# The second attention unrolled, with queries projected already transposed

### Which function is being tuned?

```python
q = (h @ Wq).reshape(B, S, NH, HD)     # NH = 32, HD = 128, S = 256, B = 4
k = (h @ Wk).reshape(B, S, KVH, HD)    # KVH = 4
v = (h @ Wv).reshape(B, S, KVH, HD)
q = _rope(q, pos)                      # halves: x1*cos - x2*sin, x1*sin + x2*cos
k = _rope(k, pos)
k = jnp.repeat(k, rep, axis=2)
v = jnp.repeat(v, rep, axis=2)
scores = jnp.einsum('bqhd,bkhd->bhqk', q, k) / jnp.sqrt(jnp.float32(HD))
scores = jnp.where(causal[None, None], scores, jnp.float32(-1000000000.0))
attn = jax.nn.softmax(scores, axis=-1)
o = jnp.einsum('bhqk,bkhd->bqhd', attn, v).reshape(B, S, NH * HD) @ Wo
x = resid + o                          # then a mixture of 32 experts, top 8
```

### What was edited?

The loops of the second attention are unrolled. Queries are projected with the weights as the stationary operand, so that they come out with the head's elements on the partitions and the tokens along the row; the transposes of the queries go. The rotary tables for queries are transposed once at the start of the kernel. The two halves of a head now lie on different partitions, so they are exchanged by two DMAs for each pair; GpSimd multiplies the exchanged rows by the sine table and adds, and VectorE's cosine product reads the projection from PSUM. GpSimd scales the probabilities. The causal mask is written by one wide matmul that opens each score bank, instead of one behind each block. Keys are transposed behind the values product. Keys and values have buffers of their own, and a bank apart from the queries'.

```diff
     def pe_scores(self, pe, it, p, P):
...
+            nc.tensor.matmul(self.diagonals(h), m.ident16[:], self.mask_twice(), start=True, stop=False,
+                             skip_group_check=True)
             for t in range(NTT):
                 lo, width = t * PART, (t + 1) * PART
-                out = m.s_ps[:, h, lo:lo + width]
-                diagonal = m.s_ps[:, h, lo + width - PART:lo + width]
-                self.pe_score(out, it, p, h, t, width)
-                last = nc.tensor.matmul(diagonal, m.ident16[:], m.mask[:], start=False, stop=True)
+                last = self.pe_score(m.s_ps[:, h, lo:lo + width], it, p, h, t, width)
             last.then_inc(self.s_full, 1)
+
+    def diagonals(self, h):
+
+        bank = self.m.s_ps[:, h, 0:2 * SEQ].rearrange("p (t n) -> p t n", t=NTT)
+        return bank[:, :, 0:PART]
+
+    def mask_twice(self):
+        return self.m.mask[:].unsqueeze(1).to_broadcast([PART, NTT, PART])
...
+    ITS = B_ITS
+    STAGES = PAIRS * B_ITS
+    POOL_NORMALISES = True
+    KV0, KV1, KT = range(3)
+    KV_AT = {0: KV0, 1: KV1}
+    KT_AT = 3
+    ROPE_AT = {1: KV0, 2: KV1}
...
-    def pe_queries_t(self, pe, it, p, P):
-        nc, m = self.m.nc, self.m
-        half = p // 2
-        unit = self.Q01 if half == 0 else self.Q11
-        wait(pe, self.rotated, self.NROT * it + self.ROT[unit] + 1)
-        wait(pe, self.qt_ready, P)
-        for h in range(2):
-            head = 2 * (p % 2) + h
-            for t in range(NTT):
-                at = h * SEQ + t * PART
-                last = nc.tensor.transpose(m.qt_ps[:, at:at + PART],
-                                           self.q_row[:, half, t, head * DH:(head + 1) * DH], m.ident[:])
-        last.then_inc(self.qt_full, 1)
...
+    def pe_queries(self, pe, P):
+
+        nc, it, p = self.m.nc, P // PAIRS, P % PAIRS
+        wait(pe, self.w_ready, 4 * (it // NB) + 3)
+        if P >= 2:
+            wait(pe, self.raw_ready, P)
+            wait(pe, self.cos_ready, P)
+        for h in range(2):
+            out = self.q_bank(P)[:, h * SEQ:(h + 1) * SEQ]
+            for c in range(NC):
+                at = c * B_QKV + (2 * p + h) * DH
+                last = three(nc, out, self.w_at(it, 0, at, DH), self.w_at(it, 1, at, DH),
+                             self.src(it, 0, c, 0, SEQ), self.src(it, 1, c, 0, SEQ), c == 0, c == NC - 1)
+        last.then_inc(self.q_full, 1)
+
+    def act_raw(self, act, P):
+        wait(act, self.q_full, P + 1)
+        wait(act, self.swapped[P % 2], self.SWAPPED * (P // 2))
+        self.m.nc.scalar.activation(self.raw[:, P % 2, :], self.q_bank(P)[:], ACT.Copy).then_inc(self.raw_ready, 1)
+
+    def sp_swap(self, sp, P):
+
+        wait(sp, self.raw_ready, P + 1)
+        wait(sp, self.q_added, P - 1)
+        half = DH // 2
+        for to, of in ((0, half), (half, 0)):
+            sp.dma_start(self.swp[to:to + half, P % 2, :], self.raw[of:of + half, P % 2, :],
+                         ).then_inc(self.swapped[P % 2], 16)
...
+    def dve_cos(self, dve, P):
+        wait(dve, self.raw_ready, P + 1)
+        wait(dve, self.qt_ready, P - 1)
+        self.m.nc.vector.tensor_tensor(self.pairs_of(self.cos_part, P),
+                                       self.q_bank(P).rearrange("p (h q) -> p h q", h=2),
+                                       self.q_table(0), ALU.mult).then_inc(self.cos_ready, 1)
+
+    def pool_rotate(self, pool, P):
+        nc = self.m.nc
+        wait(pool, self.swapped[P % 2], self.SWAPPED * (P // 2 + 1))
+        sin = self.pairs_of(self.swp, P)
+        nc.gpsimd.tensor_tensor(sin, sin, self.q_table(1), ALU.mult).then_inc(self.sin_ready, 1)
+        wait(pool, self.cos_ready, P + 1)
+        wait(pool, self.sin_ready, P + 1)
+        total = self.cos_part[:, P % 2, :]
+        nc.gpsimd.tensor_tensor(total, total, self.swp[:, P % 2, :], ALU.add).then_inc(self.q_added, 1)
+
+    def act_queries(self, act, P):
+        wait(act, self.q_added, P + 1)
+        wait(act, self.s_full, 2 * (P - PAIRS + 1))
+        self.m.nc.scalar.activation(self.qt[:, P % PAIRS, 0, :], self.cos_part[:, P % 2, :],
+                                    ACT.Copy).then_inc(self.qt_hi, 1)
...
+    def slot_pe(self, pe, P):
+
+        it, p = P // PAIRS, P % PAIRS
+        if self.runs(P):
+            self.pe_scores(pe, *self.at(P))
+        if it + 1 < self.ITS and p in self.KV_AT:
+            self.pe_kv(pe, it + 1, self.KV_AT[p])
+        if self.runs(P - 5):
+            self.pe_project(pe, *self.at(P - 5))
+        if self.runs(P - 4):
+            self.pe_values(pe, *self.at(P - 4))
+        if it + 1 < self.ITS and p == self.KT_AT:
+            self.pe_kv(pe, it + 1, self.KT)
+        if self.runs(P + 3):
+            self.pe_queries(pe, P + 3)
+        if self.runs(P - 2):
+            self.pe_prob_t(pe, (P - 2) % PAIRS, P - 2)
...
+    def slot_dve(self, dve, P):
+        it, p = P // PAIRS, P % PAIRS
+        if self.runs(P):
+            self.dve_max(dve, p, P)
+        if self.runs(P - 3):
+            self.dve_prob_t(dve, (P - 3) % PAIRS, P - 3)
+        if self.runs(P + 1):
+            self.dve_queries(dve, P + 1)
+        if self.runs(P - 1):
+            self.dve_normalise(dve, (P - 1) % PAIRS, P - 1)
...
+    def slot_pool(self, pool, P):
+        it, p = P // PAIRS, P % PAIRS
+        if self.runs(P - 1):
+            self.pool_normalise(pool, (P - 1) % PAIRS, P - 1)
+        if self.runs(P + 2):
+            self.pool_rotate(pool, P + 2)
+        if it + 1 < self.ITS and p in self.ROPE_AT:
+            self.pool_kv(pool, it + 1, self.ROPE_AT[p])
+        if p == PAIRS - 1 and self.more_weights(it):
+            self.pool_weights(pool, it)
```

More of the change, by code:

```diff
@@ L331, in _ @@
                 turn.tensor(pe, b)
+            pe.wait_ge(rope_loaded, 16)
+            pe.wait_ge(w_lo, 1)
+            for k in range(2):
+                for t in range(NTT):
+                    last = nc.tensor.transpose(w_bank(0)[:, k, t * PART:(t + 1) * PART], m.rope[:, k, t, :],
+                                               m.ident[:])
+            last.then_inc(rope_turned, 1)
         def w_views(i, part):
@@ L782, in pe_score @@
         at = h * SEQ + t * PART
-        self.m.nc.tensor.matmul(out, self.qt[:, p % 2, 0, at:at + PART], self.keys(it, p, width),
-                                start=True, stop=False)
+        return self.m.nc.tensor.matmul(out, self.qt[:, p % 2, 0, at:at + PART], self.keys(it, p, width),
+                                       start=False, stop=True, skip_group_check=True)
     def pe_values(self, pe, it, p, P):
@@ L1025, in __init__ @@
         self.w, self.w_raw = m.b_w, m.b_w_raw
[L1026 to L1029, removed]
+        self.qt = sb("qt", [PART, PAIRS, 2, 2 * SEQ], F32R)
+        work = sb("work", [PART, 6, 2 * SEQ])
+        self.raw, self.swp, self.cos_part = (work[:, 2 * i:2 * i + 2, :] for i in range(3))
+        self.k_raw = sb("k_raw", [PART, 2, DH])
+        self.k_cos = sb("k_cos", [PART, 2, DH])
+        self.k_sin = sb("k_sin", [PART, 2, DH])
         self.k_row = sb("k_row", [PART, NTT, DH])
@@ L1037, in __init__ @@
         self.w_ready = sem("w_ready")
+        self.q_full = sem("q_full")
         self.raw_ready = sem("raw_ready")
+        self.swapped = [sem(f"swapped{i}") for i in range(2)]
         self.cos_ready = sem("cos_ready")
         self.sin_ready = sem("sin_ready")
+        self.q_added = sem("q_added")
+        self.kv_full = sem("kv_full")
+        self.k_raw_ready = sem("k_raw_ready")
+        self.k_cos_ready = sem("k_cos_ready")
+        self.k_sin_ready = sem("k_sin_ready")
         self.rotated = sem("rotated")
@@ L1045, in __init__ @@
         self.join = Join(m, ctx, rows.rearrange("p (t d) -> p t d", t=NT))
-        rows = self.q_row[:].rearrange("p a t n -> p (a t n)").rearrange("p (t d) -> p t d", t=NT)
+        rows = work[:].rearrange("p a n -> p (a n)")[:, 0:NT * D].rearrange("p (t d) -> p t d", t=NT)
         self.norm2 = Norm(m, ctx, "rms", Norm.RMS)
@@ L1059, in batch, with src @@
         return it % NB
-    @staticmethod
-    def projected(it):
-        return PAIRS * (it + 1)
     def w_at(self, it, part, offset, n):
-        group = it // NB
-        return self.w[:, bass.ds((group % 2) * (2 * B_W) + (part * B_W + offset), n)]
-    def pe_unit(self, pe, it, u):
-        nc, m = self.m.nc, self.m
-        n = self.UNITS * it + u
+        at = (it // NB % 2) * (2 * B_W) + part * B_W + offset
+        return self.w[:, at:at + n]
+    def src(self, it, part, c, lo, n):
+        at = self.batch(it) * SLOT + part * NC * SEQ + c * SEQ + lo
+        return self.m.act_t[:, at:at + n]
@@ L1072, in pe_unit, with kv_bank, pe_kv @@
+    def kv_bank(self, it, u):
+        m = self.m
+        return m.y_ps if it == 0 and u == self.KV1 else m.qt_ps
+    def pe_kv(self, pe, it, u):
+        nc = self.m.nc
+        bank = self.kv_bank(it, u)
         if u == self.KT:
-            wait(pe, self.rotated, self.NROT * it + self.ROT[self.KV1] + 1)
```

(200 more changed lines are left out.)

248 lines of the change are left out of this document (90 added, 158 removed).

### Where does the old version spend its time?

How to read it: one execution, slowest core, us unless ns; L and a number is a source line. 1 busy time by engine, 2 the same in 40 slices (tenths; PEclk the granted TensorE clock), 3 DMA queues, 4 the chain that set the end, 5 groups by cost and what they waited for, 6 DMA issues and landing times. The chain is left out here.

```text
span 1027.0 us, 20816 instructions
## 1 busy us (share of the span) xinstructions
PE 935.8 (91%) x6296; PEld 834.4 (81%) x6296; DVE 693.8 (68%) x1608; ACT 582.9 (57%) x1571; POOL 393.5 (38%) x362
## 2 busy tenths in 40 slices
PE   3799999468899999999999999997989999999995
PEld 2699998357788888888888888886878888888884
DVE  7356666647788888787888888886545454454446
ACT  4788887545566566666666665665433333333333
POOL 5633333255445545545545544420022222222221
PEclk9899999788999999999999999999899999999998
DMA  6001000200000300003000000100143333333331
GB/s 196 22 1 43 20 22 1 93 20 1 1 2 20 113 20 20 20 0 112 20 20 20 20 1 20 36 1 2 30 155 107 107 107 107 107 107 108 111 102 41
DMA packets 41846, 52.96 MB, mean 52 GB/s; under 512 B 3888, under 2 KB 34224, under 8 KB 41808
## 3 DMA queue, kind: packets, MB, share of 16 engines
q1 hardware_dynamic: 40720, 51.44, 15.0%
q10 hardware_dynamic: 1088, 1.05, 0.3%
HBM read 41.86 MB, written 1.18 MB: 42 GB/s over the span
## 5 line engine op out<-in xcount | busy, mean ns | idle before, releaser
L1255 POOL TENSOR_TENSOR b_sin_part<-b_raw,rope_sb 128x512 f32<-128x512 f32 (+1 forms) x96 | 114.7, 1195 | 93.6 <-ACT b_raw L1211 93.6
L551 ACT ACTIVATE b_prob<-banks,b_negmax 128x128 f32<-128x128 f32 (+1 forms) x256 | 104.1, 425 | 17.0 <-DVE b_negmax L592 17.0
L592 DVE TENSOR_REDUCE b_negmax<-banks 128x1 f32<-128x128 f32 (+1 forms) x256 | 76.4, 349 | 54.6 <-PE banks L488 50.0
L1266 POOL TENSOR_TENSOR b_q_row<-b_cos_part,b_sin_part 128x512 f32<-128x512 f32 x64 | 82.1, 1283 | 76.0 <-DVE b_cos_part L1230 69.1
L1748 ACT ACTIVATE moe_hid<-banks 128x512 fp32r<-128x512 f32 x66 | 39.5, 598 | 126.0 <-DVE banks L1839 126.0
L608 DVE TENSOR_SCALAR b_prob<-b_prob,b_rsum 128x128 f32<-128x128 f32 (+1 forms) x256 | 106.5, 477 | 2.3
L1832 DVE TENSOR_TENSOR moe_gated<-banks,moe_share 128x512 f32<-128x512 f32 x66 | 45.6, 691 | 88.5 <-PE banks L75 83.5
L1187 ACT ACTIVATE b_qt<-banks 128x512 fp32r<-128x512 f32 x64 | 38.4, 599 | 90.5 <-PE banks L1107 90.5
L73 PE MATMUL banks<-b_w,b_ot 128*128 (+1 forms) x256 | 77.9, 304 | 12.5 <-DVE b_ot L1163 12.5
L488 PE MATMUL banks<-mask,ident 128*128 128x128 bf16 x384 | 88.4, 233 | 0.0
L617 POOL TENSOR_TENSOR a_prob<-a_prob,a_rsum 128x256 f32<-128x256 f32 x64 | 51.6, 827 | 85.7 <-DVE a_rsum L599 85.7
(11 more groups left out here) (227 smaller groups left out, 3250.4 us busy)
## 6 DMA issues: line engine op xcount, KB each, us to landing
moe_share<-gates SPq DMA_DIRECT2D x32, 512.0 KB, 3.6
b_src_t<-act_t SPq DMA_DIRECT2D x13, 512.0 KB, 2.9
b_w_raw<-in_b_wq SPq DMA_DIRECT2D x4, 1024.0 KB, 5.7
b_w_raw<-in_b_wo SPq DMA_DIRECT2D x4, 1024.0 KB, 7.7
a_src_t<-act_t SPq DMA_DIRECT2D x5, 512.0 KB, 2.9
moe_w_raw<-in_wg SPq DMA_DIRECT2D x16, 128.0 KB, 2.1
moe_w_raw<-in_wu SPq DMA_DIRECT2D x16, 128.0 KB, 2.2
moe_w_raw<-in_wd SPq DMA_DIRECT2D x16, 128.0 KB, 2.3
```

The source lines that it names most:

```text
L551: last = nc.scalar.activation(self.prob[:, p, h, lo:lo + width], m.s_ps[:, h, lo:lo + width], ACT.Exp, bias=self.negmax[:, p % 2, t, h:h + 1],
L592: last = nc.vector.tensor_reduce(self.negmax[:, p % 2, t, h:h + 1], m.s_ps[:, h, lo:lo + width], AX, ALU.max, negate=True)
L1255: nc.gpsimd.tensor_tensor(out, x, factor, ALU.mult).then_inc(self.sin_ready, 1)
L1266: nc.gpsimd.tensor_tensor(out, self.cos_part[:, par, 0:n], self.sin_part[:, par, 0:n], ALU.add).then_inc(self.rotated, 1)
```

### How long did it take before?

| | before |
|---|---|
| time, median of 3 runs | 1034.11 us (1030.66 to 1034.36) |
| the profiled execution | 1029.21 us, span 1027.0 us |
| mean granted TensorE clock | 0.969 of full speed |
| TensorE busy | 935.8 us, 91% of the span |
| VectorE busy | 693.8 us, 68% |
| ScalarE busy | 582.9 us, 57% |
| GpSimd busy | 393.5 us, 38% |

### What happened to the run time?

The kernel now needs 5.3% less time.

| | before | after |
|---|---|---|
| time, median of 4 runs | 1034.23 us (1030.66 to 1034.54) | 978.64 us (977.81 to 981.18) |
| ratio to before | | 0.9474, 95% interval 0.9447 to 0.9501 |
| span of the profiled execution | 1027.0 us | 979.4 us |
| first to last score product of the second attention | 477.3 us | 432.2 us |

The change saves 55.6 us by the medians and 47.6 us by the two profiled spans. The profiled execution of before, at 1029.21 us, was itself 5 us under its median, so the traces show a little less than the medians. Of the 47.6 us, 45.1 lie between the first and the last score product of the second attention, here called the stage (217.8 to 695.1 us of the span before). The first attention, which shares the mask code, ends 3.0 us earlier; the rest nearly cancels. The stage holds 64 pairs, so it has about 63 steps: 477.3 / 63 = 7.58 us a pair before and 6.86 us after.

The account below looks back on a forecast made before the run. The prediction took TensorE to bound the kernel. Query transposes (23 us), masks (3 us) and loops with short waits (13 us) sum to about 39 us off 1034, giving 995 us, range 978 to 1018.

Parts of the forecast that it names:

- TensorE bounds the kernel: In the second attention, TensorE was taken as the limit: busy 48.99 of 50 us, VectorE 40.64, GpSimd 25.60.
- GpSimd pays: GpSimd takes the softmax scaling, about 1.9 us a pair, reaching some 5.8 us, which fits below 6.9 with little slack.
- 1.1 us a pair for rotating keys and splitting weights: Average GpSimd time for these two jobs in each head pair, part of its forecast load of some 5.8 us.
- The query transposes: Four transposes per head pair leave TensorE, saving 0.36 us a pair, 23 us over 64 pairs.
- The masks: On TensorE, four masks a pair become two of double width, saving 0.05 us a pair, 3 us.
- The loops and the short waits: Removing loops, batch copy, shared projection bank and waits before projections saves an estimated 0.2 us a pair, 13 us.
- The ring through GpSimd, ScalarE and VectorE: Scaling, reciprocal, query subtraction and rotation wait on each other within one pair: at 8.1 us, about 1069 us; slower 0.09.
- The 0.9 us that it gave to signals and queueing: Estimated signalling and queueing time in the cycle of waits between GpSimd, ScalarE and VectorE, within its 8.1 us a pair.
- The sum: Savings on TensorE together about 39 us, so 1034 less 39 gives 995 us, range 978 to 1018.
- the 6.9 forecast: Expected pace of the second attention after the change, near 6.9 us a pair, with TensorE still the limit.

### Why the direction was right and the size too small

**The main cause.** (Each run is set against the kernel before on its own chip, so the time of before differs a little.) The gain of 55.6 us (1034.23 to 978.64) has two causes, the scaling of the probabilities taken off VectorE, which brought a third of it alone, and less work on TensorE. With the steps in the order that the change gives them, the second brings nothing without the first: with the scaling put back on VectorE and all the rest of the change in place, the kernel took 1032.53 us against 1031.8 before. Twelve times there, the four scalings of a pair met GpSimd's split of new weights and took over 4 us; the split of the next keys stood behind them, and TensorE waited for it, 48.1 us over the stage. The scaling moved alone, in the kernel before, took it to 1011.03 us against 1030.39, some 19 us. On top of that, less TensorE work brought the rest: wide masks alone 8.8 us, and the turned queries, with what goes with them, about 20 us (the kernel took 998.53 us with loops out, wide masks and scaling moved but queries still transposed).

**"TensorE bounds the kernel": the step that failed.** The forecast took TensorE for the limit because one stretch showed it busy for 48.99 of 50 us, and so gave nothing for relief of VectorE. With the same matmuls on TensorE and only VectorE relieved, the second attention shortened from 477.3 to 456.9 us. In the stretch that the forecast read it was nearly right: from the third of the 16 iterations on, four pairs went from 30.4 to 29.6 us. But 9.0 of the 20.4 us came in the first two iterations, where TensorE was not full (46.26 of 50 us). The waits that went were for the split of the outputs, which stands behind VectorE's scaling: 7.1 us of idle time shown before and none after, and probably the 6.1 us by which the transposes just ahead of it became cheaper.

Beside GpSimd's work the four scalings of a pair take 2.05 us, and 4.42 us in a bad case, where undisturbed ones take 1.01. In the bad case one scaling took 1.33 us beside a GpSimd addition of 1.29 us, and another 2.71 us beside a weight split of 2.69 us; undisturbed they take 0.28 and 0.35 us. The Trainium skill's page "SBUF — State Buffer", section "Who interferes with whom", says that a tensor_scalar in a two-port mode and a GpSimd instruction exclude each other for the length of a whole instruction. The trace agrees: the 2.71 us scaling ends at about 408.1 us, just after the weight split ends at 407.92.

**"GpSimd pays": wrong in sign.** The forecast counted the move of the scaling only as load on GpSimd, 1.9 us a pair, and gave VectorE's relief nothing. The load measured 1.66 us and fitted. The relief was worth some 19 us alone. (The forecast's 1.1 us a pair for rotating keys and splitting weights is 0.96 by the groups of its own stretch.) Still, the kernel after waits for GpSimd in places: TensorE idles 9.0 us for the weight split and 5.2 us for the rotated keys, where with the scaling on VectorE, in a slower kernel, it idles 0.4 us for GpSimd. Five iterations around these weight waits take 29.0 to 32.2 us instead of 26.4, some 20 us that the kernel after leaves; how much of them the moved scaling causes was not separated.

**The query transposes, taken off TensorE for 0.36 us a pair, 23 us: right in size.** The step from transposed to turned queries measured about 20 us. Four transposes added to each pair of the kernel after cost 16.5 us, although they take 28.3 us of TensorE by starts. In undisturbed iterations they cost 0.43 us a pair, nearly all of that; the rest was won back around the waits for weights, where waits were shorter and the clock fell less often.

**The masks, four narrow ones made two wide ones, 3 us: too small.** They were worth 8.8 us alone. By starts they went from 11.8 to 4.5 us in the second attention, and the first attention, which the forecast left out, ended about 3 us earlier.

**The loops and the short waits, 0.2 us a pair, 13 us: too large, and not by themselves a gain.** Written out alone, the loops made the kernel 31 us slower (1063.01 us), because GpSimd's weight split then overlapped VectorE's scaling in each iteration that splits weights. In the three iterations without a split they gained 0.5 us each, which would be 8 us in 16. With the scaling moved the penalty vanished, and some 5 us of gain remain for the loops, not clear of the noise (0.9673 against the product 0.9721, whose intervals touch).

**The ring through GpSimd, ScalarE and VectorE, at 8.1 us a pair the way to a slower time: did not close.** The 0.9 us that it gave to signals and queueing stand in no row. The pace was 6.86 us a pair, and transposes added to TensorE lengthened undisturbed iterations from 26.4 to 28.1 us, which they would not if a ring past TensorE set the pace. The exchanges by DMA cost GpSimd 6.9 us in 360.

**The sum: near, and in part by luck.** The pace of 6.86 us is the 6.9 forecast, and the second attention shortened by 45.1 us where the forecast had 39. But the terms were others: too much for the loops, too little for the masks, and nothing for the scaling, which brought some 19 us. The rest of the 55.6 us is 3.0 us of the first attention and 8 us by which the two profiled executions lie closer together than the medians. The measured 978.64 us lies at the very edge of the range of 978 to 1018 us.

### What carries over to other kernels?

A busy share of 98% in one stretch does not prove that an engine sets the pace of a whole stage: look at the other stretches, at what stands directly ahead of the operand it reads next, and at whether that instruction takes longer in some slots than in others. A VectorE scaling whose time doubles or quadruples beside GpSimd is a movable cost, and moving it to GpSimd itself can end the conflict. Change the placing of work before the loops: an edit that removes only overhead can shift two engines onto each other.

### What did the runs show of the hardware that was not expected?

Writing out hardware loops, with every operation kept, cost 2.9%, by alignment: in the iterations that split weights the four scalings of a pair took 4.42 us where undisturbed ones took 1.01, and in those without a split the kernel was faster than before (29.9 us for four pairs against 30.4).

A subtraction on VectorE with both inputs in SBUF suffers as well. With one input in PSUM it took 0.678 to 0.693 us; with both in SBUF and the scaling on VectorE it took 0.676 to 1.623 us beside GpSimd, 1.065 us on average. The Trainium skill's page "SBUF — State Buffer", section "Who interferes with whom", says that a VectorE instruction with two SBUF inputs contends with a GpSimd instruction that reads SBUF, and the trace agrees.

After a wait of 3.00 us for weights, TensorE's products of 256 columns came 0.21 us apart instead of 0.12, which is its 1.2 GHz level, for about 6 us; the granted clock over the seven microseconds behind that wait was 0.58, and 0.76 behind the two later ones. With useless transposes added the waits took 2.56 us, and the clock was 1.00 behind two of the three and 0.77 behind the other. That is probably one reason why the transposes cost 16.5 us and not the 28.3 of their own time.
